# A four-layer graph network on one core: self edges masked in the index, edge features added from PSUM

## The chip, the cores and the metric

The kernel runs on one core of a Trainium2 chip. The metric is the device time of one execution in microseconds (us). The engines are PE (TensorE: matmul, PEld its weight load), DVE (VectorE), ACT (ScalarE), POOL (GpSimd) and SP (SyncE). SBUF is the on-chip memory that all of them read and write, PSUM the banks that PE writes and that DVE and ACT can also read and write.

## The reference

There are 12,500 nodes with 32 features and 200,000 edges, sorted by destination. Four layers follow one another, each on `h = relu(layernorm(x))` and each added to `x`. What matters here are the last two:

```python
# layer 2
m = relu(node_feat[src] + edge_feat)
neigh = segment_sum(m, dst)
x = x + (1 + eps) * node_feat + neigh
# layer 3; row = src, col = dst
w = where(row != col, 1.0, 0.0)          # a self edge counts nothing
dis = rsqrt(1 + segment_sum(w, col))
x = x + dis * (segment_sum(w * (dis * h)[row], col) + dis * h)
```

Layer 0 is a mean over neighbours with a dense layer; layer 1 is six steps of messages through edge-dependent 32x32 matrices with a GRU.

## The kernel before, in words

Each sum over edges is one "sweep", the function `dense_phase(kind)`: kind 0 for layer 0, kind 1 six times for layer 1, kind 2 for layer 2 (with relu), kind 3 for layer 3 (the last). Edges are cut into 1563 tiles of 128 edges, ten tiles to a group, 157 groups to a sweep; the last group has three tiles. A sweep is a software pipeline over the groups `s`: every engine has its own loop (`sweep(engine, step)`), eight steps written out, then a loop of four steps a turn, and the engines meet only through semaphores. There is no planner; on each engine the order of the instructions is the order in the code.

For one group of a sweep of kind 0, 2 or 3:

- SP loads the ten columns of source indices (`indices`, tile `idxb`, four buffers) and, for kind 2, the edge features, 128 x 320 floats (`features`, line 884, tile `ehg`, two buffers). Before it loads features of group g it waits for `e_pay`, the count of groups whose payload is ready, to reach g-1.
- POOL runs a tiny `pool_tick` instruction (line 912), then ten indirect gathers (line 915), each of 128 rows of 32 floats from the node features `feat` into `xg[:, r, j, :]` (four buffers r). The index column that a gather goes by lies in SBUF. POOL waits only for the indices and for the sums of the group three before.
- DVE (functions `window`, `messages`) copies two columns (line 955), then builds the membership matrix (line 968): 128 x 1280 comparisons of node numbers 0 to 127, which lie in PSUM bank 7, with `dstrel_t`, the destination of each edge relative to the group's first node, in SBUF. Then it waits for the group's gathers. For kind 2 it adds the edge features to the gathered rows (line 975, both operands in SBUF) and takes the relu in place (line 979). For kind 3 it multiplies the gathered rows by the self-edge mask `w_t` (line 983, both operands in SBUF). Either raises `e_pay`.
- PE (functions `sums`, `carry_on`) waits for the membership matrix, the gathers and, for kinds 1 to 3, `e_pay`. It multiplies each tile's matrix with its rows (line 1071, ten products into one PSUM bank) and adds what the preceding group carried over (line 1078).
- ACT (function `store`) copies the sums out (line 1111) and issues their store to DRAM (line 1115).

The pieces that the change touches are these:

```python
wait(sp, e_pay, g - 1)                                    # SP, kind 2
dve.tensor_tensor(xg[...], xg[...], ehg[...], ALU.add)    # DVE, kind 2, L975
dve.tensor_scalar(xg[...], xg[...], 0.0, None, ALU.max)   # DVE, kind 2, L979
dve.tensor_tensor(xg[...], xg[...], w_t[...], ALU.mult)   # DVE, kind 3, L983
```

Of the kernel before, what the change touches and what calls it, by code (L numbers as in the profile page):

```python
# [22 lines left out]
GT = 10  # L23
# [15 lines left out]
def bass_gnn(nc, x, srcg, src_t, dst_t, dst_rows, ef_e, ef_t, w0, b0, lin0, lin0_b, en1, en1_b,  # L39
# [3 lines left out]
    with ExitStack() as ctx:  # L43
# [786 lines left out]
        def dense_phase(kind):  # L830
# [34 lines left out]
            with nc.Block() as block:  # L865
                @block.sync
                def _(sp):
                    def indices(g, m, r):
                        wait(sp, e_ga[r], m * (16 * GT))
                        sp.dma_start(idxb[:, r, :], srcg[bass.ds(g, 1), :, :].rearrange("o q t -> (o q) t")  # L870
                                     ).then_inc(e_idx[r], 16)

                    def features(g, b):
                        if kind == 0:
                            wait(sp, e_hp, g - 1)
                            sp.dma_start(eft[0:2 * D, b, :], ef_t[bass.ds(g, 1), :, :].rearrange("o q n -> (o q) n")
                                         ).then_inc(e_ef[b], 16)
                        if kind == 1:
                            wait(sp, e_s1, g - 1)
                            sp.dma_start(ehg[:, b, :], ehid[bass.ds(g, 1), :, :].rearrange("o q n -> (o q) n")  # L880
                                         ).then_inc(e_ld[b], 16)
                        if kind == 2:
                            wait(sp, e_pay, g - 1)
                            sp.dma_start(ehg[:, b, 0:GT * D], ef_e[bass.ds(g, 1), :, :].rearrange("o q n -> (o q) n")
                                         ).then_inc(e_ld[b], 16)

                    def slot_nodes(g, b):
                        wait(sp, e_mat, g - 1)
                        sp.dma_start(ncol[:, b, 1:2], slotnode0[0:1, bass.ds(g * SL, SL)].rearrange("o (a c) -> (o a) c", c=1)
                                     ).then_inc(e_nc[b], 16)  # L890

                    def step(s, n, b, m, r):
                        if isinstance(s, int) and s == 0:
                            indices(0, 0, 0)
                        if inside(s + 1):
                            indices(s + 1, m + (r == 3), (r + 1) % 4)
                        if inside(s):
                            features(s, b)
                        if kind == 1 and inside(s - 1):
                            slot_nodes(s - 1, 1 - b)  # L900
                    sweep(sp, step)
# [20 lines left out]
                @block.vector  # L922
                def _(dve):
                    counts = iota_w if kind == 1 else iota_n
                    dve.tensor_copy(ps[7][:, 0:counts.shape[1]], counts[:, :]).then_inc(e_io, 1)
                    dve.memset(gs[:, :, 2:1 + WIN], 0.0).then_inc(e_cz, 1)
                    dve.memset(cp[:, :, :], 0.0).then_inc(e_cz, 1)
                    if kind == 1:
                        dve.memset(sx4[:, :, :], 0.0).then_inc(e_cz, 1)
                    if kind == 0:  # L930
                        dve.memset(xe[:, :, :, D + 1:D + 2], 1.0).then_inc(e_cz, 1)
                    dve.wait_ge(e_io, 1)

                    def spread(g, n, b, m, r):

                        wait(dve, e_s1, g - 1)
                        dve.tensor_copy(rk[:, b, :], rank_t[:, bass.ds(g * GT, GT)]).then_inc(e_rk, 1)
                        wait(dve, e_rk, g + 1)
                        dve.tensor_tensor(onehot[:, b, :].rearrange("p (j w) -> p j w", w=W),
                                          rk[:, b, :, None].to_broadcast([128, GT, W]),  # L940
                                          ps[7][:, None, 0:W].to_broadcast([128, GT, W]), ALU.is_equal).then_inc(e_oh, 1)
                        wait(dve, e_ga[r], m * (16 * GT) + 16 * n_tiles(g))
                        for j in range(n_tiles(g)):
                            q = (GT * b + j) % 4
                            wait(dve, e_pt, g * GT + (j - 3))
                            dve.scalar_tensor_tensor(  # L946
                                xm[:, q, :].rearrange("p (i w) -> p i w", w=W),
                                ps[7][:, None, 0:W].to_broadcast([128, D, W]), rk[:, b, j:j + 1],
                                xg[:, r, j, :, None].to_broadcast([128, D, W]),
                                ALU.is_equal, ALU.mult).then_inc(e_xm, 1)  # L950

                    def window(g, n, b):

                        wait(dve, e_ch, g - 1)
                        dve.tensor_copy(gs[:, b, 0:2], gsel[:, bass.ds(g, 1), :].rearrange("p g c -> p (g c)")  # L955
                                        ).then_inc(e_oh if kind != 1 else e_gs, 1)
                        if kind == 1:
                            wait(dve, e_nc[b], (n + 1) * 16)
                            wait(dve, e_gs, g + 1)
                            dve.tensor_scalar(same[:, b, :], iota_n[0:SL, :], gs[0:SL, b, 0:1], ncol[:, b, 1:2],  # L960
                                              ALU.add, ALU.is_equal).then_inc(e_mat, 1)

                    def messages(g, n, b, m, r):
                        wait(dve, e_s1, g - 1)
                        if kind == 0:
                            dve.tensor_copy(xe[:, r, :, D:D + 1].rearrange("p j o -> p (j o)"),
                                            w_t[:, bass.ds(g * GT, GT)])
                        dve.tensor_tensor(member[:, b, :, :], ps[7][:, None, 0:WIN].to_broadcast([128, GT, WIN]),  # L968
                                          dstrel_t[:, bass.ds(g * GT, GT), None].to_broadcast([128, GT, WIN]), ALU.is_equal
                                          ).then_inc(e_mat, 1)  # L970
                        if kind == 2:
                            wait(dve, e_ga[r], m * (16 * GT) + 16 * n_tiles(g))
                            wait(dve, e_ld[b], (n + 1) * 16)
                            nt = n_tiles(g)
                            dve.tensor_tensor(xg[:, r, 0:nt, :], xg[:, r, 0:nt, :],  # L975
                                              ehg[:, b, 0:nt * D].rearrange("p (j d) -> p j d", d=D), ALU.add
                                              ).then_inc(e_xm, 1)
                            wait(dve, e_xm, g + 1)
                            dve.tensor_scalar(xg[:, r, 0:nt, :], xg[:, r, 0:nt, :], 0.0, None, ALU.max).then_inc(e_pay, 1)  # L979
                        if kind == 3:  # L980
                            wait(dve, e_ga[r], m * (16 * GT) + 16 * n_tiles(g))
                            nt = n_tiles(g)
                            dve.tensor_tensor(xg[:, r, 0:nt, :], xg[:, r, 0:nt, :],  # L983
                                              w_t[:, bass.ds(g * GT, nt), None].to_broadcast([128, nt, D]), ALU.mult
                                              ).then_inc(e_pay, 1)

                    def step(s, n, b, m, r):
                        if kind == 1:
                            if inside(s):
                                spread(s, n, b, m, r)  # L990
                            if inside(s - 2):
                                window(s - 2, *back(2, n, b))
                        elif inside(s):
                            window(s, n, b)
                            messages(s, n, b, m, r)
                    sweep(dve, step)

                @block.tensor
                def _(pe):
# [63 lines left out]
                    def sums(g, n, b, m, r):  # L1063

                        pe.wait_ge(e_mat, g + 1)
                        pe.wait_ge(e_ga[r], m * (16 * GT) + 16 * n_tiles(g))
                        if kind != 0:
                            pe.wait_ge(e_pay, g + 1)
                        wait(pe, e_cp, g - 1)
                        for j in range(n_tiles(g)):  # L1070
# [30 lines left out]
                def _(act):  # L1101
# [17 lines left out]
                    def step(s, n, b, m, r):  # L1119
                        if inside(s) and kind == 0:  # L1120
                            act.wait_ge(e_hp, s + 1)
                            wait(act, e_hs[b], n * 16)
                            for q in range(-(-GT // 4)):
# [3 lines left out]
                            act.wait_ge(e_hr, s + 1)  # L1127
                            act.dma_start(ehid[bass.ds(s, 1), :, :].rearrange("o q n -> (o q) n"), ehg[:, b, :]
                                          ).then_inc(e_hs[b], 16)
                        if inside(s) and kind == 1:  # L1130
                            wait(act, e_cq, s - 1)
                            for j in range(n_tiles(s)):
# [401 lines left out]
```

## Time and profile before

| what | value |
|---|---|
| three runs | 18844.76, 18844.86, 18879.12 us; median 18844.86 us |
| profiled execution | 18857.28 us, its span 18855.4 us |
| busy share of the span | PE 73%, POOL 72%, PEld 53%, DVE 41%, ACT 32% |
| sweep of kind 0 | first pool_tick at 151.55 us, last gather ends at 2113.41 us |
| sweep of kind 2 | first pool_tick at 14739.69 us, last gather ends at 16726.85 us |
| sweep of kind 3 | first pool_tick at 16806.62 us, last gather ends at 18799.61 us |

The span is the time from the first instruction to the last. The busy shares are means over stages with different limits, so the sweeps of kinds 2 and 3 have to be read by themselves: together they hold 4,000 of the 18,855 us.

### The profile page before, as it was taken

How to read it: one execution, taken by the hardware profiler on the slowest of the kernel's cores; microseconds unless marked ns; L12 is line 12 of the kernel's file. 1: busy time of each engine (PE TensorE's matmuls, PEld its weight loads, DVE VectorE, ACT ScalarE, POOL GpSimd, SP SyncE). 2: the span in 40 equal slices, each digit the busy share in tenths (PEclk: the TensorE clock that was granted, in tenths of full speed). 3: DMA queues.
4: the chain of work that ended last, by engine and by line, in shares of the span. 5: the costliest groups of instructions: out<-in, count | busy, mean ns of one | idle time of the engine just before them, and what ended most of it. 6: DMA issues, size and time to landing. Idle time of an engine off the chain costs nothing. (4 is left out here: it accounts for less than half of the span.)

```text
span 18855.4 us, 347831 instructions
## 1 busy us (share of the span) xinstructions
PE 13715.2 (73%) x105836; PEld 10015.8 (53%) x105836; DVE 7715.7 (41%) x15834; ACT 6060.3 (32%) x17350; POOL 13627.9 (72%) x15495
## 2 busy tenths in 40 slices
PE   4777688888888788878888788878888333333333
PEld 4666555555555555555555555555555333333333
DVE  2111255545555455545555455545555211121111
ACT  0111244444444444444444444444444000000000
POOL 5777577766777577757777577757777577767776
PEclk9999999988999899989999899989999555555555
DMA  3444222222222222222222222222222111110000
GB/s 74 79 81 80 66 68 66 68 64 61 68 67 67 59 67 67 68 59 67 68 66 68 59 67 67 66 59 68 68 66 64 31 28 27 28 25 15 15 15 20
DMA packets 1216409, 1077.21 MB, mean 57 GB/s; under 512 B 808924, under 2 KB 1059275, under 8 KB 1214257
## 3 DMA queue, kind: packets, MB, share of 16 engines
q1 hardware_dynamic: 517300, 716.31, 12.0%
q0 software_dynamic: 450144, 231.37, 8.8%
q10 hardware_dynamic: 248688, 126.31, 2.2%
q8 instruction: 116, 1.90, 0.0%
q14 instruction: 161, 1.32, 0.0%
HBM read 927.17 MB, written 145.58 MB: 57 GB/s over the span
## 5 line engine op out<-in xcount | busy, mean ns | idle before, releaser
L915 POOL DMA_INDIRECT xg<-feat,idxb x12504 | 11888.0, 951 | 3615.3 <-issue 3433.1
L1013 PE MATMUL bank<-xm,ehg 128*128 128x384 f32 x18756 | 7345.1, 550 | 1591.1 <-DVE xm L946 1506.9
L946 DVE SCALAR_TENSOR_TENSOR xm<-bank,rk,xg 128x384 f32<-128x384 f32 x9378 | 5468.8, 614 | 5366.8 <-DMA xg<-feat,idxb 4176.3
L1013 PEld LDWEIGHTS bank<-xm,ehg 128*128 128x128 f32 x18756 | 3930.1, 216 | 4502.6 <-issue 2508.0
L1134 ACT ACTIVATE gb<-bank 128x384 f32<-128x384 f32 x9378 | 4446.4, 492 | 3823.0 <-PE bank L1013 3820.5
L1071 PE MATMUL bank<-xg,gb 128*128 128x32 f32 x6252 | 1392.1, 401 | 2601.1 <-DVE xg L983 1308.5
L1071 PEld LDWEIGHTS bank<-xg,gb 128*128 128x128 f32 x6252 | 1357.1, 331 | 2636.0 <-issue 2631.6
L915 POOL DMA_INDIRECT gb<-feat,idxb x1563 | 1478.6, 946 | 452.0 <-issue 431.8
L1030 PE MATMUL bank<-gb,w 128*32 128x120 f32 x60288 | 1740.5, 267 | 4.9 <-ACT ct L1148 4.9
L1111 ACT ACTIVATE cp<-bank 128x32 f32<-128x32 f32 (+1 forms) x471 | 93.6, 199 | 5041.6 <-PE bank L1078 5039.7
L955 DVE COPY gs<-gsel 128x2 f32 (+1 forms) x1413 | 255.5, 181 | 3397.6 <-PE bank L1078 3336.8
L1030 PEld LDWEIGHTS bank<-gb,w 128*32 128x32 f32 x60288 | 1500.3, 110 | 37.3 <-issue 5.4
L1142 ACT ACTIVATE sx<-bank 32x36 f32<-32x36 f32 (+1 forms) x3768 | 704.2, 187 | 2348.8 <-PE bank L1041 2315.1
L1071 PE MATMUL bank<-gb 128*128 128x34 f32 x3126 | 696.7, 406 | 517.8 <-issue 387.4
L912 POOL TENSOR_TENSOR pool_tick<-pool_tick 1x1 f32<-1x1 f32 x1413 | 259.0, 183 | 1046.1 <-DMA idxb<-in_srcg 931.6
L1071 PEld LDWEIGHTS bank<-gb 128*128 128x128 f32 x3126 | 678.7, 331 | 626.7 <-issue 626.5
L1019 PEld LDWEIGHTS bank<-onehot,xg 128*128 128x128 f32 (+1 forms) x5628 | 746.1, 172 | 300.0
L1058 PE MATMUL bank<-en_bd,eft 65*128 65x256 f32 x1570 | 724.4, 648 | 97.1 <-DMA eft<-in_ef_t 97.1
L1019 PE MATMUL bank<-onehot,xg 128*128 128x48 f32 (+1 forms) x5628 | 718.9, 247 | 0.0
L968 DVE TENSOR_TENSOR gb<-bank,dstrel_t 128x1280 f32<-128x1280 f32 x471 | 702.2, 1491 | 0.0
L1058 PEld LDWEIGHTS bank<-en_bd,eft 65*128 65x128 f32 x1570 | 509.0, 336 | 210.1 <-issue 97.4
L1125 ACT ACTIVATE ehg<-bank 128x512 f32<-128x512 f32 (+1 forms) x471 | 213.9, 526 | 702.2 <-PE bank L1058 702.2
(154 smaller groups left out, 6216.6 us busy)
## 6 DMA issues: line engine op xcount, KB each, us to landing
ehg<-ehid SPq DMA_DIRECT2D x942, 640.0 KB
xg<-feat,idxb POOLq DMA_INDIRECT x12504
ehid<-ehg ACTq DMA_DIRECT2D x157, 640.0 KB
eft<-in_ef_t SPq DMA_DIRECT2D x157, 160.0 KB, 3.3
ehg<-in_ef_e SPq DMA_DIRECT2D x157, 160.0 KB
gb<-feat,idxb POOLq DMA_INDIRECT x1563
idxb<-in_srcg SPq DMA_DIRECT2D x1413, 5.0 KB
nodesum<-cp ACTq DMA_DIRECT2D x1413, 16.0 KB
```

Of the source, the lines that this page charges most:

```text
L912: pool.tensor_tensor(pool_tick[0:1, b:b + 1], pool_tick[0:1, 2:3], pool_tick[0:1, 3:4], ALU.add).then_inc(e_tk, 1)
L915: pool.indirect_dma_start(out=xe[:, r, j, 0:D], out_offset=None, in_=feat[:, :], in_offset=bass.IndirectOffsetOnAxis(ap=idxb[:, r, j:j + 1 ...
L946: dve.scalar_tensor_tensor(xm[:, q, :].rearrange("p (i w) -> p i w", w=W), ps[7][:, None, 0:W].to_broadcast([128, D, W]), rk[:, b, j:j + 1 ...
L955: dve.tensor_copy(gs[:, b, 0:2], gsel[:, bass.ds(g, 1), :].rearrange("p g c -> p (g c)")).then_inc(e_oh if kind != 1 else e_gs, 1)
L968: dve.tensor_tensor(member[:, b, :, :], ps[7][:, None, 0:WIN].to_broadcast([128, GT, WIN]), dstrel_t[:, bass.ds(g * GT, GT), None].to_broa ...
L1013: pe.matmul(ps[q][:, 0:D * W], lhsT=ehg[:, b, KF * j:KF * j + KF], rhs=xm[:, q, :], start=True, stop=True).then_inc(e_pt, 1)
L1019: last = pe.matmul(ps[4][0:D * k, W * j:W * (j + k)], lhsT=xg[:, r, j:j + k, :].rearrange("p j d -> p (j d)"), rhs=onehot[:, b, W * j:W * ...
L1030: last = pe.matmul(ps[5][D * c:D * c + D, 0:SL], lhsT=w2[:, k + c, :], rhs=gb[:, b, k + c, :], start=(k == 0), stop=(k == D - 4))
L1058: last = pe.matmul(ps[q // 2][:, 2 * KF * (q % 2):2 * KF * (q % 2) + 2 * KF], lhsT=eft[:, b, EDGES * q:EDGES * q + EDGES], rhs=en1_bd[:, : ...
L1071: last = pe.matmul(ps[4 + 2 * b][:, 0:DW], lhsT=member[:, b, j, :], rhs=xe[:, r, j, :], start=(j == 0), stop=False)
L1134: act.activation(gb[:, b, :, W * j:W * j + W], ps[(GT * b + j) % 4][:, 0:D * W].rearrange("p (i w) -> p i w", w=W), ACT.Copy).then_inc(e_g, 1)
L1142: last = act.activation(cols(sx4[rows, b, :]), cols(ps[4][rows, 0:SL]), ACT.Copy)
```

## The change

In the sweep of kind 3 the multiplication of the gathered rows by the mask is taken out. In its place two DVE instructions run once, ahead of the sweep: they set the relative destination of every self edge to -1, which no node number equals, so its row in the membership matrix is zero. PE then no longer waits for `e_pay` in this sweep.

In the sweep of kind 2 ACT copies the group's edge features from SBUF into PSUM bank 0 or 1 (after they are loaded and after DVE has added those of the group two before), ahead of the `store` of the preceding group. DVE waits for that copy (`e_hr`) where it waited for the load, and adds from PSUM. SP waits for the copy where it waited for `e_pay`.

```diff
 # SP, features, kind 2
-wait(sp, e_pay, g - 1)
+wait(sp, e_hr, g - 1)
 # DVE, ahead of the sweep
+if kind == 3:
+    dve.tensor_tensor(dstrel_t[:, :], dstrel_t[:, :], w_t[:, :], ALU.mult).then_inc(e_io, 1)
+    dve.wait_ge(e_io, 2)
+    dve.scalar_tensor_tensor(dstrel_t[:, :], w_t[:, :], -1.0, dstrel_t[:, :], ALU.add, ALU.add).then_inc(e_io, 1)
+    dve.wait_ge(e_io, 3)
 # DVE, messages, kind 2
-wait(dve, e_ld[b], (n + 1) * 16)
+wait(dve, e_hr, g + 1)
 dve.tensor_tensor(xg[:, r, 0:nt, :], xg[:, r, 0:nt, :],
-                  ehg[:, b, 0:nt * D].rearrange("p (j d) -> p j d", d=D), ALU.add
+                  ps[b][:, 0:nt * D].rearrange("p (j d) -> p j d", d=D), ALU.add
                   ).then_inc(e_xm, 1)
 # DVE, messages, kind 3
-if kind == 3:
-    wait(dve, e_ga[r], m * (16 * GT) + 16 * n_tiles(g))
-    dve.tensor_tensor(xg[:, r, 0:nt, :], xg[:, r, 0:nt, :],
-                      w_t[:, bass.ds(g * GT, nt), None].to_broadcast([128, nt, D]), ALU.mult).then_inc(e_pay, 1)
 # PE, sums
-if kind != 0:
+if kind == 2:
     pe.wait_ge(e_pay, g + 1)
 # ACT, step, ahead of store(s - 1)
+if inside(s) and kind == 2:
+    wait(act, e_ld[b], (n + 1) * 16)
+    wait(act, e_xm, s - 1)
+    act.activation(ps[b][:, 0:nt * D], ehg[:, b, 0:nt * D], ACT.Copy).then_inc(e_hr, 1)
```

## Rows read from the trace of the kernel before

**Rows 1.** The page's costliest groups: gathers of kind 0 (busy us, mean ns | idle before).

```profile
L915 POOL DMA_INDIRECT gb<-feat,idxb x1563 | 1478.6, 946 | 452.0 <-issue 431.8 <-DMA gb<-feat,idxb 0.3
```

**Rows 2.** Groups of instructions by line and shape, window of the kind-2 sweep.

```profile
L915 POOL DMA_INDIRECT xg<-feat,idxb x1563 | 1504.0, 962 | 451.9 <-issue 432.3 <-DMA xg<-feat,idxb 0.3
...
L975 DVE TENSOR_TENSOR xg<-xg,ehg 128x320 f32<-128x320 f32 x156 | 77.0, 494 | 786.7 <-DMA xg<-feat,idxb 786.7
```

**Rows 3.** The same view, window of the kind-3 sweep.

```profile
L915 POOL DMA_INDIRECT xg<-feat,idxb x1563 | 1509.8, 966 | 451.9 <-issue 433.5 <-DMA xg<-feat,idxb 0.3
```

**Rows 4.** Timeline of one kind-3 group (start us, duration us, engine, line).

```profile
17509.46 0.49 DVE L983 TENSOR_TENSOR xg<-xg,w_t 128x320 f32<-128x320 f32 x1 [5.38 <-DMA xg<-feat,idxb]
17509.58 1.19 POOL L915 DMA_INDIRECT xg<-feat,idxb  x1 [0.30 <-issue]
17510.20 4.45 PE L1071 MATMUL bank<-xg,gb 128*128 128x32 f32 x20 [7.92 <-DVE xg L983]
```

**Rows 5.** Timeline of one kind-2 group.

```profile
15503.91 0.49 DVE L975 TENSOR_TENSOR xg<-xg,ehg 128x320 f32<-128x320 f32 x1 [4.92 <-DMA xg<-feat,idxb]
15504.14 1.08 POOL L915 DMA_INDIRECT xg<-feat,idxb  x1 [0.30 <-issue]
15504.43 0.33 DVE L979 TENSOR_SCALAR xg<-xg 128x320 f32<-128x320 f32 x1
...
15509.92 0.20 ACT L1111 ACTIVATE cp<-bank 128x32 f32<-128x32 f32 x1 [12.47 <-PE bank L1078]
...
15510.17 1.49 DVE L968 TENSOR_TENSOR gb<-bank,dstrel_t 128x1280 f32<-128x1280 f32 x1
15510.52 0.94 POOL L915 DMA_INDIRECT xg<-feat,idxb  x1 [0.30 <-issue]
15510.87 0.34 ACTq L1115 DMA_DIRECT2D nodesum<-cp  x1
```

**Rows 6.** Timeline, kind 2: a gather that starts 0.03 us after line 975.

```profile
16406.46 0.56 DVE L975 TENSOR_TENSOR xg<-xg,ehg 128x320 f32<-128x320 f32 x1 [5.14 <-DMA xg<-feat,idxb]
16406.49 0.94 POOL L915 DMA_INDIRECT xg<-feat,idxb  x1 [0.30 <-issue]
16407.04 0.53 DVE L979 TENSOR_SCALAR xg<-xg 128x320 f32<-128x320 f32 x1
```

**Rows 7.** Timeline, kind 2: one of the longest gathers.

```profile
16050.69 1.25 POOL L915 DMA_INDIRECT xg<-feat,idxb  x1 [0.30 <-issue]
```

**Rows 8.** Line 979 by itself (duration ns min/median/max; two shapes).

```profile
L979 DVE TENSOR_SCALAR xg<-xg x157: 209/326/538, 14754.2 to 16732.1; 128x320 f32<-128x320 f32 x156, 128x96 f32<-128x96 f32 x1
```

**Rows 9.** Timeline, a kind-1 sweep: a copy that starts 0.53 us into a gather.

```profile
2445.03 0.94 POOL L915 DMA_INDIRECT xg<-feat,idxb  x1 [0.30 <-issue]
2445.56 0.40 DVE L955 COPY gs<-gsel 128x2 f32 x1
```

**Rows 10.** Timeline, a kind-1 sweep: a copy that starts 0.52 us into a gather.

```profile
3698.00 0.94 POOL L915 DMA_INDIRECT xg<-feat,idxb  x1 [0.30 <-issue]
3698.52 0.16 DVE L955 COPY gs<-gsel 128x2 f32 x1
```

**Rows 11.** Timeline, a kind-1 sweep: a tensor_scalar that starts 0.37 us into a gather.

```profile
2505.33 0.94 POOL L915 DMA_INDIRECT xg<-feat,idxb  x1 [0.30 <-issue]
...
2505.70 0.35 DVE L960 TENSOR_SCALAR same<-iota_n,gs,ncol 120x128 f32<-120x128 f32 x1
```

**Rows 12.** Timeline, start of the kind-3 sweep.

```profile
16805.57 1.48 DVE L968 TENSOR_TENSOR gb<-bank,dstrel_t 128x1280 f32<-128x1280 f32 x1
...
16806.95 0.96 POOL L915 DMA_INDIRECT xg<-feat,idxb  x1 [0.15 <-issue]
...
16820.43 0.49 DVE L983 TENSOR_TENSOR xg<-xg,w_t 128x320 f32<-128x320 f32 x1 [13.37 <-DMA xg<-feat,idxb]
```

**Rows 13.** Groups by line: DVE on 128x1664 and 128x1570 floats, in the setup.

```profile
L256 DVE SCALAR_TENSOR_TENSOR fnode<-drow,first 128x1664 f32<-128x1664 f32 x1 | 1.9, 1892 | 0.0
...
L265 DVE TENSOR_TENSOR dstrel_t<-tcol_i,base 128x1570 f32<-128x1570 int32 x1 | 1.8, 1776 | 0.0
```

**Rows 14.** Timeline of the kind-0 sweep: ACT's 128x512 copy out of PSUM.

```profile
515.83 0.60 ACT L1125 ACTIVATE ehg<-bank 128x512 f32<-128x512 f32 x1 [4.24 <-PE bank L1058]
```

**Rows 15.** Waits of SP's queue in the kind-2 sweep (us in total, times, longest).

```profile
SPq L884 <- DVE xg L979: 1797.7, 155, 13.9
```

## What the change will do: the prediction

> **What bounds the kernel now.** I read the page first, its busy slices, to find the two stages that the change touches: in both POOL is the busiest engine, and PE, DVE and ACT mostly wait. Then I took the groups of instructions by line in the window of each sweep. In each of the three sweeps of this form POOL issues 1563 gathers, with the same idle time before them (452 us, nearly all "issue", a fixed 0.30 us before each), but the gathers are busy for 1478.6 us in kind 0, 1504.0 in kind 2 and 1509.8 in kind 3 [rows 1 to 3]. POOL waits for nobody in these rows, so the sweep lasts as long as its gathers: a shorter DVE, PE or ACT part is worth nothing by itself, and a shorter gather is worth its whole difference. So the question was where 25.4 us (kind 2) and 31.2 us (kind 3) of extra gather time come from.
>
> The timeline answers it. The reader should look at the gather that runs beside DVE's add or multiplication. It is the second of the next group, and it takes 1.08 us in kind 2 and 1.19 in kind 3 where its neighbours take 0.94 [rows 4, 5]. In rows 4 the DVE instruction ends at 17509.95 and the gather at 17510.77, 0.82 later; in rows 5 at 15504.40 and 15505.22, again 0.82 later. Both groups fit one reading: the gather stands still early on until the DVE instruction with two SBUF operands is over, and then needs its remaining 0.82 us. Rows 6 are the converse: the gather starts within 0.03 us of the DVE instruction, takes its normal 0.94, and DVE takes 0.56 where 0.49 is usual. Somebody holds a path into SBUF and the other waits. Over a sweep this is 25.4 / 157 = 0.16 us a group in kind 2 and 31.2 / 157 = 0.20 us in kind 3.
>
> **What does not hold a gather up.** Line 968 runs 1.49 us over a gather that starts 0.35 us after it and still takes 0.94 [rows 5]. It too is a tensor_tensor, but one operand lies in PSUM. That is the form that the change gives to line 975.
>
> **Kind 3, the sum.** The multiplication goes, 157 times. What is left on DVE beside the gathers is the copy of two columns and line 968, neither of which lengthens a gather. The gathers fall to the sum of kind 0: 1509.8 - 1478.6 = 31.2 us off. Behind the last full group the path runs through DVE to PE: from the start of line 983 to PE's first product it is 0.74 us [rows 4], of which I keep about 0.1 for the semaphore; with the short group at the end, where half of that stands on the path, 0.9 us off. The removed wait of PE is covered, as PE has 7.92 us of idle time per group [rows 4].
>
> The two new instructions have 1570 elements a partition. Their nearest rows take 1.78 us (the same shape) and 1.89 us (1664 elements) [rows 13], so 1.8 us each, 3.65 together with a semaphore between. They push the first membership matrix from 16805.57 to about 16809.2; nobody needs it before the first group's rows are there at 16820.4 [rows 12], so that is hidden by 10 us. But both have two SBUF operands, and POOL's first gather starts at 16806.95, inside them. If it stands still until 16809.2 and then takes 0.82, it ends at 16810.0 and not at 16807.9: 2.1 us on, with 0 as the other bound. I take 2.1, as rows 4 and 5 say that this form of instruction wins. Kind 3: -31.2 - 0.9 + 2.1 = -30.0 us.
>
> **Kind 2, the sum.** The add from PSUM should no longer stop the gather; its length stays 0.49, as line 968 has the same fixed part (1.49 us for 1280 elements against 0.49 for 320: 1.04 ns an element, 0.16 us fixed) [rows 5]. That would give 1504.0 - 1478.6 = 25.4 us. Then the maximum, line 979, comes next, and it has never yet met an undelayed gather, as the add always went ahead. It costs something if it stops one. A DVE copy that starts 0.53 us into a gather takes 0.40 instead of 0.16, one at 0.52 takes 0.16, and both gathers take 0.94 [rows 9, 10]. So a gather has a second moment, from 0.53 to about 0.77 us after its start, when it holds something that copies need too. Line 979 is of that kind: 0.55 us into a gather it takes 0.53 instead of 0.33 [rows 6]. What it does to a gather when it comes first depends on how long it holds on. The 320 elements stream in 0.17 us (0.326 against 0.209 for 96, so 0.52 ns an element), the other 0.16 is fixed [rows 8].
>
> When will it start? It starts 0.52 after the add [rows 5], and a delayed gather's duration tells the offset: duration = offset of the add + 0.49 + 0.82, so the maximum starts at duration - 0.79 into the gather. The mean duration is 0.94 + 0.16 = 1.10, so 0.31 on average; the longest, 1.25 [rows 7], gives 0.46. With a hold of 0.17 the average maximum is off at 0.48, before 0.53, and only the late ones cost something, up to 0.10 us. With a hold of the whole 0.33 the average costs 0.31 + 0.33 - 0.53 = 0.11 us, 157 x 0.11 = 17 us. A third row decides for the short hold: line 960 runs from 0.37 to 0.72 into a gather, over the moment 0.53, and the gather takes 0.94 [rows 11]. It streams only 128 elements, so it does not exclude all of the cost. I take 0.03 us a group, 5 us, with 0 and 17 as ends.
>
> The Trainium skill speaks against both halves at this point. Its page "SBUF — State Buffer" (section "Who interferes with whom") says that whoever is first, a DVE instruction in a two-port mode or GpSimd, has the shared port pair for the whole instruction; by that rule the maximum would cost the 17 us. The same section infers that a tensor_tensor does not stop descriptor generation, which needs only the write side; by that the gain would be nothing. Rows 4 and 5 disagree with the latter for these indirect gathers.
>
> **The copy on ACT, and the waits.** One copy of 128x320 per group: 0.20 us for 32 elements [rows 5] and 0.60 for 512 [rows 14] give 0.20 + 288 x 0.83 ns = 0.44 us. ACT issues it behind the preceding store, whose DMA issue ends at 15511.21 [rows 5], so it is done at about 15511.65, just when line 968 ends. DVE then still waits 786.7 / 156 = 5.0 us for its gather [rows 2]; that is the cover, and the copy costs nothing. Behind the DVE wait stand the maximum, the next group's copy and matrix, and PE waits for those; POOL only for sums three groups back. In front of ACT's store the copy adds 0.44 us to a store that nothing waits for within 5 us. At the end of the sweep, where no gather covers it, 0.2 us. SP's queue now waits on the maximum (1797.7 us in all, [rows 15]); the copy of the same group always comes earlier, so features and the indices behind them are issued earlier, never later. Kind 2: -25.4 + 5 + 0.2 = -20.2 us.
>
> **Sum.** -30.0 - 20.2 = -50.2 us against the profiled execution's own 18857.28 us, so 18807.1. That execution is 12.4 us above the median of 18844.86; against the median the forecast is 18795 us (-0.27%). About 0.2%, 38 us, is what a measurement of this kernel can tell from no change.
>
> **Rivals.** (1) The maximum takes the add's place and holds for its whole length: 17 us instead of 5, sum -38, 18807; if the add's landing also moves some 0.05 us later, 8 us more, -30, 18815. For it: the maximum and a gather do exclude one another [rows 6]. Against it: line 960 [rows 11]. (2) An operand in PSUM relieves nothing when the other and the output are still the gathered tile: kind 2 keeps its 25.4 us, sum -30, 18815. Against it: line 968 in rows 5, though its output is another tile. (3) The gathers are long for another reason than DVE's second operand, and the change does nothing for time: 18845, or +2 for the two instructions ahead. This is what the inference named above would make of it; the 0.82 us in two sweeps speaks against it. (4) Slower: in kind 2 the ring copy, add, maximum, sums, store, copy becomes the pace. In rows 5 it takes from 15503.91 to 15511.21, 7.3 us, and with the copy 7.7, against a group's 12.7 (7.7 and the 5.0 of DVE's wait). It decides once another 5 us come in, say a feature load that the copy has to wait for each time; every 0.1 us beyond costs 16 us, and 0.6 us beyond would make the kernel slower by 38 us and more. The load is issued two groups ahead, 25 us, so this is unlikely.
>
> **How the numbers follow.** Forecast 0.64, with its own range from 18787 (all of 56.6 us, and the 0.9) to 18807 (5 us become 17). Rival 1 0.18, rival 2 0.06, rival 3 0.04, rival 4 0.04, something not thought of 0.04. The range takes in rivals 1 and 2 and some 6 us of scatter on either side: 18780 to 18821. Faster by over 0.2%: the forecast and a little of rival 1, 0.68. Within 0.2%: the rest of rival 1, rivals 2 and 3, 0.27. Slower: 0.05.
>
> **What the changed profile would show.** The gathers of kind 3 busy for about 1480 us, with only the first two longer than 1 us; those of kind 2 for about 1484, none stopped by the add. If kind 2 has its second gathers at 1.05 to 1.15, rival 1 holds; at the same durations as now, rival 2. A new ACT line with 157 copies of about 0.44 us, and DVE's wait before line 975 ended by the gather and not by ACT. Wrong would be the whole argument if the gathers' sum stayed at 1510 in kind 3, or if POOL were to wait for anything but its own issue.

## The result, and the profile after

The changed kernel takes 18788.58 us (median of 8 runs, 18787.99 to 18795.50) against 18844.81 before (8 runs, 18837.01 to 18879.12): 56.2 us less, ratio 0.9969 with a 95% interval of 0.9958 to 0.9980. The forecast was 18795 in a range of 18780 to 18821. The gain is not much above the 0.2% at which this kernel can be told from itself, so the profile has to say whether it is the gain that was meant.

The gathers of the three sweeps of this form, kind 0 on the page, kinds 2 and 3 in the groups of instructions by line in the window of each sweep (busy us, mean ns | idle before), answer to [rows 1 to 3]:

```profile
L915 POOL DMA_INDIRECT gb<-feat,idxb x1563 | 1477.3, 945 | 452.1 <-issue 432.4
```

```profile
L915 POOL DMA_INDIRECT xg<-feat,idxb x1563 | 1477.0, 945 | 452.1 <-issue 432.6 <-DMA xg<-feat,idxb 0.3
...
L981 DVE TENSOR_TENSOR xg<-xg,bank 128x320 f32<-128x320 f32 x156 | 76.1, 488 | 759.3 <-DMA xg<-feat,idxb 759.3
L1134 ACT ACTIVATE bank<-ehg 128x320 f32<-128x320 f32 x156 | 68.8, 441 | 228.3 <-issue 203.1 <-DMA ehg<-in_ef_e 25.2
L985 DVE TENSOR_SCALAR xg<-xg 128x320 f32<-128x320 f32 x156 | 53.5, 343 | 5.4
```

```profile
L915 POOL DMA_INDIRECT xg<-feat,idxb x1563 | 1478.4, 946 | 452.1 <-issue 432.2 <-DMA xg<-feat,idxb 0.3
```

All three are now alike; 1504.0 became 1477.0 and 1509.8 became 1478.4, and the idle time before the gathers did not move (451.9 and 452.1 us). The add (line 981 now) is as long as before and still waits for its gathers alone, 759.3 us in all; ScalarE's new copy (line 1134) takes 0.44 us and ends none of DVE's waits except in the last, short group.

By stages: from the first pool_tick of kind 2 to that of kind 3 the profiled execution took 16806.62 - 14739.69 = 2066.93 us before and 16769.05 - 14727.59 = 2041.46 after, 25.5 less; from there to the end of the span 18855.4 - 16806.62 = 2048.8 and 18786.7 - 16769.05 = 2017.7, 31.1 less. Together this is 56.6 us, close to the 56.2 by which the medians differ. The two profiled executions differ by 12.1 us more, ahead of the first of these ticks, in code that the change does not touch; in the profiles of the nine experiments below that tick lies anywhere from 14726.9 to 14738.2.

One group of kind 2 after, in its timeline (start us, duration us), where [rows 5] stood:

```profile
15514.10 0.44 ACT L1134 ACTIVATE bank<-ehg 128x320 f32<-128x320 f32 x1 [1.27 <-issue]
...
15519.27 0.49 DVE L981 TENSOR_TENSOR xg<-xg,bank 128x320 f32<-128x320 f32 x1 [4.90 <-DMA xg<-feat,idxb]
15519.31 0.94 POOL L915 DMA_INDIRECT xg<-feat,idxb  x1 [0.30 <-issue]
...
15519.79 0.33 DVE L985 TENSOR_SCALAR xg<-xg 128x320 f32<-128x320 f32 x1
```

The copy is done 4.7 us ahead of the add, and the gather beside add and maximum takes its plain 0.94. And the start of the last sweep, where [rows 12] stood:

```profile
16768.06 1.73 DVE L934 TENSOR_TENSOR dstrel_t<-dstrel_t,w_t 128x1570 f32<-128x1570 f32 x1
16769.05 0.78 POOL L912 TENSOR_TENSOR pool_tick<-pool_tick 1x1 f32<-1x1 f32 x1 [81.08 <-DMA idxb<-in_srcg]
16769.82 1.79 DVE L936 SCALAR_TENSOR_TENSOR dstrel_t<-w_t,dstrel_t 128x1570 f32<-128x1570 f32 x1
16769.98 2.47 POOL L915 DMA_INDIRECT xg<-feat,idxb  x1 [0.15 <-issue]
```

POOL's tick stands still until line 934 is over (0.78 instead of 0.18 us), and the first gather until line 936 is over: it ends at 16772.45, 0.84 after 16771.61, and takes 2.47 instead of 0.96. That is 0.60 + 1.51 = 2.1 us, the price that the forecast put on the two instructions, though it laid all of it on the gather and none on the tick.

SP's queue in kind 2 (us in total, times, longest), where [rows 15] stood, now waits for the copy and for the gathers in front of the indices:

```profile
SPq L884 <- ACT bank L1134: 1168.0, 153, 11.7
SPq L870 <- DMA xg<-feat,idxb: 602.4, 153, 11.7
```

### The profile page after: what moved, and what is told of

Read it like the earlier page. It is cut to its first block and busy times, and to the rows that moved or that the text cites. A ratio compares the mean times of both kernels' runs of the same rounds, so it can differ in the third digit from the quotient of the medians.

```text
span 18786.7 us, 347573 instructions
## 1 busy us (share of the span) xinstructions
PE 13702.2 (73%) x105836; PEld 10009.6 (53%) x105836; DVE 7641.2 (41%) x15679; ACT 6127.1 (33%) x17507; POOL 13559.5 (72%) x15495
## 5 line engine op out<-in xcount | busy, mean ns | idle before, releaser
L915 POOL DMA_INDIRECT gb<-feat,idxb x1563 | 1477.3, 945 | 452.1 <-issue 432.4
```

The lines of the kernel that those rows point to most:

```text
L915: pool.indirect_dma_start(out=xe[:, r, j, 0:D], out_offset=None, in_=feat[:, :], in_offset=bass.IndirectOffsetOnAxis(ap=idxb[:, r, j:j + 1 ...
```

## The experiments

**The theories.** The opening of this document has every engine write SBUF; in these traces PE's products all go to PSUM banks, and no row shows PE writing SBUF. Operand theory: a gather stands still while DVE runs an instruction that reads two operands from SBUF, so the gain hangs on where the operand lies and on nothing else. Release theory: the gain comes from PE, SP or DVE being let go earlier (no wait of PE in kind 3, a different wait of SP and a different place of the add in kind 2). The first four runs tell these apart.

**The last sweep's half alone.** From the changed kernel, everything of kind 2 is as before.

```diff
-wait(dve, e_hr, g + 1)
+wait(dve, e_ld[b], (n + 1) * 16)
-... ps[b][:, 0:nt * D] ..., ALU.add        # add, SP's wait and ScalarE's copy as before
+... ehg[:, b, 0:nt * D] ..., ALU.add
```

> The last sweep's half alone; the relu sweep is as before. If DVE's reading of two SBUF operands holds the gathers up (operand theory), the last sweep's gathers fall from 1509.8 to about 1478 us and those of the relu sweep stay at 1504: the kernel is 30 to 31 us faster than before, ratio 0.9984. If the gain of the full change comes from DVE, PE or SP being released earlier (release theory), it is a different share, and the relu sweep may move too.

Measured: 18819.78 us, ratio to before 0.9986 (0.9977 to 0.9995). Gathers of kind 2, then of kind 3, by line in their windows:

```profile
L915 POOL DMA_INDIRECT xg<-feat,idxb x1563 | 1505.0, 963 | 452.0 <-issue 430.8 <-DMA xg<-feat,idxb 0.3
```

```profile
L915 POOL DMA_INDIRECT xg<-feat,idxb x1563 | 1478.5, 946 | 452.0 <-issue 432.3 <-DMA xg<-feat,idxb 0.3
```

27.7 us off a before of 18847.52 by the medians, where 30 to 31 were expected. The gathers give 1509.8 - 1478.5 = 31.3, in kind 3 only; by the stages of the profiles it is 31.1 us less in kind 3 and 1.4 more in kind 2.

**The relu sweep's half alone.** The multiplication by the mask, its place ahead of `e_pay` and PE's wait are as before; the two instructions ahead of the last sweep are gone.

> The relu sweep's half alone; the last sweep multiplies the gathered rows as before. Operand theory: the relu sweep's gathers fall from 1504.0 to about 1478 us, the last sweep's stay at 1510, and the kernel is about 25 us faster than before, ratio 0.9987. The two halves add up to the 56 us of the full change. Release theory: less than 25, as in this sweep PE still waits for the payload, and DVE does the same two instructions.

Measured: 18823.31 us, ratio 0.9987 (0.9978 to 0.9996), 24.2 us off. Gathers of kind 2, then of kind 3:

```profile
L915 POOL DMA_INDIRECT xg<-feat,idxb x1563 | 1477.1, 945 | 452.1 <-issue 432.2 <-DMA xg<-feat,idxb 0.3
```

```profile
L915 POOL DMA_INDIRECT xg<-feat,idxb x1563 | 1506.7, 964 | 452.1 <-issue 432.5 <-DMA xg<-feat,idxb 0.3
```

Each half leaves the gathers of the other sweep long. By the medians the halves, 27.7 and 24.2, add up to 51.9 and not to the 56.2 of the full change; the difference is within the scatter of these runs, some 7 to 11 us from the fastest to the slowest. In kind 3 the same code had 1509.8 before and has 1506.7 here, so the gathers of a sweep differ by 3 us from one profile to another.

**The multiplication kept, its mask in PSUM.** DVE does more than before in kind 3 and PE waits for it as before; the two instructions ahead of the sweep are gone. Against the kernel before, kind 3 differs in the place of the second operand and in the small copy that brings it there; kind 2 is that of the full change.

```diff
+wait(dve, e_pay, g - 1)
+dve.tensor_copy(ps[b][:, 0:GT], w_t[:, bass.ds(g * GT, GT)]).then_inc(e_xm, 1)    # before the gathers land
+wait(dve, e_xm, g + 1)
 wait(dve, e_ga[r], m * (16 * GT) + 16 * n_tiles(g))
-dve.tensor_tensor(xg[...], xg[...], w_t[:, bass.ds(g * GT, nt), None]..., ALU.mult).then_inc(e_pay, 1)
+dve.tensor_tensor(xg[...], xg[...], ps[b][:, 0:nt, None]..., ALU.mult).then_inc(e_pay, 1)
```

> The full change, but the last sweep multiplies the gathered rows by the mask as before, and PE waits for it as before; only the mask's ten columns of the group are first copied by DVE to PSUM and the multiplication reads them there. Operand theory: the gathers of the last sweep take 1478 us although no work was taken off DVE or PE, and the time is that of the full change within 3 us (18786 to 18792). Release theory: the last sweep keeps its 1510 us and the time is 31 us above that of the full change (about 18820).

Measured: 18793.26 us, ratio 0.9972 (0.9961 to 0.9982); 4.7 us above the full change, a little more than the 3 us expected, and 54.3 below before. The two sweeps do not hold this difference: from the first tick of kind 2 to the end the profiles have 18791.9 - 14732.85 = 4059.1 us here and 18786.7 - 14727.59 = 4059.1 with the full change. It lies ahead of them, in code that neither touches. The gathers of kind 3 are at their shortest, and the timeline shows the multiplication beside an undelayed gather:

```profile
L915 POOL DMA_INDIRECT xg<-feat,idxb x1563 | 1476.9, 945 | 452.1 <-issue 434.0 <-DMA xg<-feat,idxb 0.3
```

```profile
17504.02 0.49 DVE L986 TENSOR_TENSOR xg<-xg,bank 128x320 f32<-128x320 f32 x1 [5.06 <-DMA xg<-feat,idxb]
17504.17 0.94 POOL L915 DMA_INDIRECT xg<-feat,idxb  x1 [0.30 <-issue]
```

For kind 3 the release theory falls: no work and no wait was taken away, and the gain is there.

**The copy kept, the add from SBUF.** The converse in kind 2: ScalarE's copy and DVE's wait for it stay, SP waits for the payload as before.

```diff
-... ps[b][:, 0:nt * D].rearrange("p (j d) -> p j d", d=D), ALU.add
+... ehg[:, b, 0:nt * D].rearrange("p (j d) -> p j d", d=D), ALU.add
```

> The full change, but DVE adds the edge features from SBUF as before; the copy to PSUM by ScalarE is still made and waited for, and SP waits for the payload as before, as the features are still read. Operand theory: the relu sweep's gathers are back at 1504 us, 18814 in all, 25 us above the full change. Release theory (the new wait or ScalarE's copy moves the add to a better place): the gathers stay near 1478 us and the time near 18789.

Measured: 18822.19 us, ratio 0.9988 (0.9979 to 0.9997). One group of kind 2 in its timeline, and the sweep's gathers:

```profile
15506.12 0.49 DVE L981 TENSOR_TENSOR xg<-xg,ehg 128x320 f32<-128x320 f32 x1 [5.03 <-DMA xg<-feat,idxb]
15506.24 1.19 POOL L915 DMA_INDIRECT xg<-feat,idxb  x1 [0.30 <-issue]
```

```profile
L915 POOL DMA_INDIRECT xg<-feat,idxb x1563 | 1505.1, 963 | 452.1 <-issue 432.4 <-DMA xg<-feat,idxb 0.3
```

The gather again ends 0.82 us after the add, and the whole gain of kind 2 is gone: its stage takes 2069.5 us in the profile against 2041.5 with the full change and 2066.9 before. The median is 8 us above the 18814 expected, in runs that lie 14 us apart. SP's wait went back together with the operand, but POOL's idle time before the gathers is the same with either (452.1 us), so the wait is not what the gathers lose. For these two instructions, an add and a multiplication, the operand theory holds in both directions.

**What the maximum can and cannot do.** The forecast gave 5 us back to the maximum, and none was lost (1477.0). Its instruction is of a form that was seen to wait for gathers, so the question was whether it can stop one at all. Two runs put a long instruction on spare memory (a part of the tile `gb` that this sweep does not use) behind the maximum, right over the third gather of the next group, and two put one in the maximum's place.

```diff
 dve.tensor_scalar(xg[...], xg[...], 0.0, None, ALU.max).then_inc(e_pay, 1)
+...  # a wait of DVE for its own last spare instruction
+dve.tensor_scalar(spare[:, 5120:7680], spare[:, 2560:5120], 1.0, None, ALU.mult)             # one run
+dve.tensor_tensor(spare[:, 6400:7680], spare[:, 2560:3840], spare[:, 3840:5120], ALU.add)   # the other
```

> The full change, and in the relu sweep DVE runs behind the maximum a tensor_scalar on 2560 spare floats of SBUF (a product with 1.0 into other spare floats; the output is the reference's), about 1.5 us, right over the group's third gather. If an instruction of the maximum's kind holds a gather that comes to its second moment (0.53 us after its start) until it is over, the third gather takes about 1.45 instead of 0.94 us, 80 us in all, 18870. If the gather never waits for such an instruction and only the instruction waits for the gather, nothing: 18789, and the new instruction is some 0.2 us longer than 1.5.

Measured: 18931.30 us, ratio 1.0044 (1.0029 to 1.0059), 143 us above the full change. One group in its timeline:

```profile
15504.56 1.63 DVE L988 TENSOR_SCALAR gb<-gb 128x2560 f32<-128x2560 f32 x1
...
15505.18 1.82 POOL L915 DMA_INDIRECT xg<-feat,idxb  x1 [0.30 <-issue]
```

Neither number was right. The instruction runs until 15506.19 and the gather ends at 15507.00, 0.81 later: the gather stood still at its first moment, as it does for two SBUF operands, 0.88 us and not the 0.5 of its second moment. 157 x 0.88 is 138 us, and the sweep's gathers sum to 1617.7 us, 140.7 more than with the full change.

> The same place, but a tensor_tensor sum of 1280 and 1280 spare floats of SBUF, 1.49 us. Operand theory: the third gather starts 1.25 us after the second, inside it, stands still until its end at about 2.3 and needs 0.82 more: about 1.85 instead of 0.94 us, 140 us in all, 18930. If it is not the reading of two SBUF operands but touching the gathered tile that held the gathers, nothing: 18789.

Measured: 18917.23 us, ratio 1.0038 (1.0024 to 1.0051), 129 us above the full change, where the operand theory said 140; the sweep's gathers sum to 1606.5 us, 129.5 more.

```profile
15510.02 1.49 DVE L988 TENSOR_TENSOR gb<-gb 128x1280 f32<-128x1280 f32 x1
...
15510.55 1.77 POOL L915 DMA_INDIRECT xg<-feat,idxb  x1 [0.30 <-issue]
```

The gather ends at 15512.32, again 0.81 after the instruction (15511.51). The memory that it touches has nothing to do with the gathered rows, so it is the form of the instruction and not the tile that stops a gather. The run before narrows the operand theory: a tensor_scalar with one operand in SBUF stops a gather at its first moment just as two operands do.

Both hit the first moment, and the maximum starts after it. So two more runs, with the relu left out of the computation, put an instruction of 0.83 us in the maximum's place, where it lies over the second moment alone:

```diff
-dve.tensor_scalar(xg[...], xg[...], 0.0, None, ALU.max).then_inc(e_pay, 1)
+...  # a wait of DVE for its own last spare instruction
+dve.tensor_scalar(spare[:, 5120:6400], spare[:, 2560:3840], 1.0, None, ALU.mult).then_inc(e_pay, 1)           # one run
+dve.tensor_tensor(spare[:, 5120:5760], spare[:, 2560:3200], spare[:, 3840:4480], ALU.add).then_inc(e_pay, 1) # the other
```

> The full change, but the relu sweep leaves the maximum out (the relu is not computed) and runs in its place a tensor_scalar on 1280 spare floats of SBUF, 0.83 us instead of 0.33: it starts some 0.4 us into the second gather, past its first moment (about 0.1), runs over its second (0.53 to 0.77) and is over before the third gather reads. If an instruction of this kind, once started, holds a gather at its second moment, the second gather ends 0.4 us after it, at 1.65 instead of 0.94: 110 us in all, 18899. If a gather stops for such an instruction only at its first moment, nothing: 18789.

Measured: 18847.52 us, ratio to before 1.0001 (0.9992 to 1.0011), 59 us above the full change; the expectation had 110 or nothing. One group, and the sweep's gathers:

```profile
15508.21 0.49 DVE L981 TENSOR_TENSOR xg<-xg,bank 128x320 f32<-128x320 f32 x1 [4.76 <-DMA xg<-feat,idxb]
15508.25 1.42 POOL L915 DMA_INDIRECT xg<-feat,idxb  x1 [0.30 <-issue]
15508.73 0.83 DVE L987 TENSOR_SCALAR gb<-gb 128x1280 f32<-128x1280 f32 x1
```

```profile
L915 POOL DMA_INDIRECT xg<-feat,idxb x1563 | 1537.5, 984 | 452.1 <-issue 433.1 <-DMA xg<-feat,idxb 0.3
```

The instruction ends at 15509.56 and the gather at 15509.67, 0.11 later; wherever the instruction starts 0.24 to 0.51 us into its gather, this is 0.11 to 0.13. From 0.52 on it is the instruction that waits (1.05 to 1.07 instead of 0.83 us) and the gather that keeps its 0.94. So an instruction of this form does stop a gather at the second moment and for its whole length, but the gather then needs 0.12 us and not 0.41: it can wait until 0.82 us after its start before anything is lost (the 0.82 us of the first moment are counted from DVE's end, these from the gather's start). 1537.5 - 1477.0 = 60.5 us agrees with the 59 of the medians.

> The same, relu left out, but with a tensor_tensor sum of 640 and 640 spare floats of SBUF in that place, also 0.83 us. If a tensor_tensor with two SBUF operands stops a gather only at its first moment, nothing: 18789, and it is not delayed itself. If it stops one at the second moment too, the second gather takes about 1.65 us: 110 us in all, 18899.

Measured: 18790.35 us, ratio to before 0.9971 (0.9960 to 0.9982), the time of the full change.

```profile
15506.28 0.94 POOL L915 DMA_INDIRECT xg<-feat,idxb  x1 [0.30 <-issue]
15506.77 0.82 DVE L987 TENSOR_TENSOR gb<-gb 128x640 f32<-128x640 f32 x1
```

Two SBUF operands do not stop a gather at its second moment, and are not stopped themselves: the sweep's gathers sum to 1477.6 us, and the instruction takes its 0.82 or 0.83 wherever it starts. Where it starts late enough to run into the next gather, it shows the first moment: if it is over 0.12 us after that gather's start or sooner, the gather takes its 0.94 or 0.95, and if it is over at 0.15, 0.97, which is again 0.82 after its end.

**The two instructions out of POOL's way.** They run while the sums of the relu sweep are loaded, in a stretch without gathers.

```diff
 # behind the relu sweep, beside SP's load of the sums
+if kind == 2:
+    @block.vector
+    def _(dve):
+        ...  # the two instructions on dstrel_t, taken from the start of the sweep of kind 3
```

> The full change, but the two instructions that mask the relative destinations run while the sums of the relu sweep are loaded, when POOL has no gathers and DVE waits. The first tick and gather of the last sweep take 0.18 and 0.96 us instead of 0.78 and 2.47: 2.1 us less in the profile, about 18786, ratio to before 0.9968; against the full change it is at the edge of what the runs can tell. If the two instructions delayed nothing that counts, 18789.

Measured: 18791.00 us (18787.54 to 18791.55), ratio 0.9971 (0.9960 to 0.9982).

```profile
16773.35 0.18 POOL L912 TENSOR_TENSOR pool_tick<-pool_tick 1x1 f32<-1x1 f32 x1 [81.64 <-DMA idxb<-in_srcg]
16773.68 0.96 POOL L915 DMA_INDIRECT xg<-feat,idxb  x1 [0.15 <-issue]
```

Tick and gather are free, and from this tick to the end of the span (18789.0) it is 2015.7 us against 2017.7 with the full change, 2.0 of the 2.1 us that were expected. The medians cannot show it: 18791.0 against 18788.6, each from runs that lie 4 to 8 us apart, so it is not shown to be a faster version.

## Why the prediction was right, and the step that missed

**What sets the sweeps' time** was read rightly: POOL's gathers, and nothing but what lengthens them. The stage differences, 25.5 and 31.1 us, are those of the gathers' sums, 27.0 and 31.4, but for small terms around them. In kind 2 POOL waits 1.3 us longer for the first indices of the next sweep (81.08 against 79.76 us; 79.8 to 82.2 over all the profiles here), where the forecast had 0.2 for the end of the sweep. In kind 3 the first tick takes 0.6 us longer and the end behind the last gather 0.5 us less, where the forecast had 0.9.

**Why the gathers were long** was read rightly from [rows 4, 5]: the long gather ends 0.82 us after the end of the DVE instruction in both sweeps. The mask read from PSUM and the copy left unused show it, in both directions. The sum of kind 0 before, 1478.6, was not quite the floor that the forecast took it for: kind 2 came to 1477.0, kind 0 itself, untouched, to 1477.3, and kind 3 without its slow first gather to 1476.9.

**Kind 3** was forecast at -30.0 and came out at -31.1 us. The price of the two instructions ahead, 2.1 us, was hit as a sum; that POOL's tick waits for them too, 0.60 of it, was not foreseen.

**The copy on ACT** costs what was worked out, 0.44 us, and is hidden with 4.7 us of cover where 5.0 were forecast. SP's loads come earlier, as said: that of the features started 1.01 us behind the add in the group of [rows 5] and starts 4.57 us ahead of it in the group shown above, and that of the indices moved from 1.54 to 0.05 us behind it. The slower rival, a ring through the copy, is not seen: SP waits more than 1,000 us for the copy and the copy still ends 4.7 us ahead of the add.

**The maximum missed.** The term of 5 us was 0, which is most of the way from -50.2 to -56.6. The step that failed was the moment by which a gather has to be let through. From the copy that had to wait when it started 0.53 us into a gather [rows 9] I took 0.53 as the moment at which a gather loses time; about 0.53 is when it begins to hold others off, but it only loses time if it is held beyond 0.82. And line 960 over 0.37 to 0.72 [rows 11] did not show a short hold, as I said: it ends before 0.82, and the hold lasts the whole instruction, as the 0.83 us in the maximum's place showed.

The start of the maximum was off too: 0.27 to 0.55 us into its gather, 0.42 on average, and not 0.31, as the add now starts some 0.10 us ahead of that gather and not 0.21; why it lands later is not shown. By the forecast's own deadline of 0.53 even the short hold of 0.17 us would then have cost 0.42 + 0.17 - 0.53 = 0.06 us a group, 9 us in all, and the whole hold of 0.33 us 0.22 a group, 35 us. That the cost was 0, one end of the range given for this term, is thus not to the credit of the short hold.

In the changed kernel 145 maxima start at 0.50 us at the latest: all take 0.33 us and are over by 0.83, and their gathers take 0.94 to 0.96. The other 11 start at 0.51 or later, lose their turn and wait themselves, 0.54 to 0.58 us long. This is one of the 11:

```profile
14892.21 0.94 POOL L915 DMA_INDIRECT xg<-feat,idxb  x1 [0.30 <-issue]
14892.73 0.57 DVE L985 TENSOR_SCALAR xg<-xg 128x320 f32<-128x320 f32 x1
```

So rival 1 had its mechanism (the hold lasts the whole instruction) and not its price. The page "SBUF — State Buffer" of the Trainium skill has both sides of it: that the first holds the pair for the whole instruction (section "Who interferes with whom"), and that the other goes on about 115 ns after DVE's end (section "A bandwidth-pool intuition that's wrong (but worth ruling out)"). The 0.11 to 0.13 us of the run with 0.83 us agree with it. The inference of the former section that a tensor_tensor does not stop descriptor generation agrees with the run of two SBUF operands at the second moment (18790 us) and not with two SBUF operands at the first (+129 us). That only the second moment is the descriptor generation meant there would fit both, but no run shows what the gather does at either.

## What to carry to other kernels

Where POOL's indirect gathers set the pace, look in the timeline for the one gather per turn that is longer than its neighbours, and at which DVE instruction it ends a fixed time after. Here an operand moved to PSUM by an idle engine freed the gather without taking work off DVE; what that was worth is the sum of the gathers' extra time (27.0 us in kind 2) and no more. Two instructions that exclude one another have two numbers, when the one begins to hold and when the other begins to lose, and a trace in which the one always wins shows only the first.

## What the runs showed of the hardware that was not expected

An indirect gather of 0.94 us has two places where DVE can stop it. At about 0.12 us (0.94 - 0.82) it is stopped by a DVE instruction with two SBUF operands and by a tensor_scalar from SBUF to SBUF alike, and ends 0.80 to 0.84 us after either. Later it holds off copies and tensor_scalars that start from about 0.51 to 0.53 (a maximum at 0.51 took 0.58 instead of 0.33 us, a copy at 0.53 took 0.40 instead of 0.16), and loses time itself only if one that started before lasts beyond 0.82 or so; then it ends 0.11 to 0.13 us after it. An instruction with two SBUF operands did nothing there (1477.6 us for the sweep's gathers). POOL's own instruction on a single element waits in the same way (0.78 instead of 0.18 us beside a DVE instruction of 1.73 us). What the gather does at the two places, no run here shows.
